# Turning gathered rows with transposing DMAs instead of TensorE in a mixture-of-experts stage

## The edit

From the second pass on, the eight 128x128 blocks of `xg_hl` are turned by eight transposing DMAs from SBUF to SBUF, issued by ScalarE after the third group of GELUs of the pass before; TensorE waits for all eight by a semaphore per buffer. The transposes on TensorE and the copy on ScalarE remain only for the first pass. The rows are split into high and low one group of hidden columns sooner than before.

```diff
--- before.py
+++ after.py
@@ -387,6 +387,7 @@
         w_hi_done, w_lo_done = sem("w_hi_done"), sem("w_lo_done")
 
         xn_done, xg_hi_done, xg_lo_done, xgtr_done, xgT_done = (sem(n) for n in ("xn_done", "xg_hi_done", "xg_lo_done", "xgtr_done", "xgT_done"))
+        turned_in = [sem(f"turned_in{b}") for b in range(2)]
         up_mm, gelu_done, hid_hi, hid_lo, down_mm, y_done = (sem(n) for n in ("up_mm", "gelu_done", "hid_hi", "hid_lo", "down_mm", "y_done"))
         out_stored = [sem(f"out_stored{b}") for b in range(2)]
 
@@ -853,8 +854,18 @@
 
             def rows_hi(t):
                 act.wait_ge(xn_done, t + 1)
-                at_least(act, xgtr_done, t)
+                if t == 1:
+                    act.wait_ge(xgtr_done, 1)
+                if t > 1:
+                    act.wait_ge(turned_in[(t - 1) % 2], 16 * 2 * KC * (t // 2))
                 act.activation(xg_hl[:, 0, :], xn[:, :], ACT.Copy, scale=SCALE).then_inc(xg_hi_done, 1)
+
+            def rows_turn(t):
+                act.wait_ge(xg_lo_done, t + 1)
+                at_least(act, up_mm, FQ * (t - 1))
+                for k in range(2):
+                    for c in range(KC):
+                        act.dma_start(xgT[t % 2][:, k, c, :], xg_hl[:, k, c * P:(c + 1) * P], transpose=True).then_inc(turned_in[t % 2], 16)
 
             def rows_T(t):
                 act.wait_ge(xgtr_done, t + 1)
@@ -879,13 +890,13 @@
                         act.wait_ge(up_mm, FQ * t + g + 1)
                         at_least(act, hid_lo, FQ * t + g - 1)
                     act.activation(hid[g % 2][:, q, :], bank[g][:, q * P:(q + 1) * P], ACT.Gelu_apprx_tanh, bias=b1_now[:, f:f + 1], scale=UNSCALE).then_inc(gelu_done, 1)
-                    if f == 2 * FQ - 1 and t + 1 < SLOTS_MOE:
+                    if f == FQ - 1 and t + 1 < SLOTS_MOE:
                         rows_hi(t + 1)
+                    if f == 3 * FQ - 1 and t + 1 < SLOTS_MOE:
+                        rows_turn(t + 1)
                     if q == FQ - 1 and t < len(LATE_HI):
                         for c in LATE_HI[t].get(g, ()):
                             late_high(c)
-                if t + 1 < SLOTS_MOE:
-                    rows_T(t + 1)
                 if t < len(LATE_HI):
                     for c in LATE_HI[t].get(FQ, ()):
                         late_high(c)
@@ -1373,7 +1384,7 @@
                     if t + 1 < SLOTS_MOE:
                         if g == 0:
                             rows_xn(t + 1)
-                        if g == 2:
+                        if g == 1:
                             rows_lo(t + 1)
                     if t < len(LATE_LO):
                         for c in LATE_LO[t].get(g, ()):
@@ -1569,7 +1580,10 @@
                     pe.wait_ge(w_lo_done, PARTS * KC)
                 else:
                     pe.wait_ge(slot_w1, t)
-                pe.wait_ge(xgT_done, t + 1)
+                if t == 0:
+                    pe.wait_ge(xgT_done, 1)
+                else:
+                    pe.wait_ge(turned_in[t % 2], 16 * 2 * KC * ((t + 1) // 2))
                 for f in range(FC):
                     g, q = f // FQ, f % FQ
                     if q == 0:
@@ -1589,8 +1603,6 @@
                         pe.wait_ge(hid_lo, FQ * t + f // FQ + 1)
                     for i, (s, w) in enumerate(((0, w2_hi), (0, w2_lo), (1, w2_hi))):
                         ins = pe.matmul(bank[4 + t % 2], hidT[:, s, f, :], w[:, f, :], start=(f == 0 and i == 0), stop=(f == FC - 1 and i == 2))
-                    if f == FC // 2 and t + 1 < SLOTS_MOE:
-                        row_transposes(t + 1)
                 ins.then_inc(down_mm, 1)
```

## What the kernel has to compute

```python
def ffn(x, router_w, w1, b1, w2, b2):
    ctx = jnp.cumsum(x, axis=1) / denom
    probs = softmax(einsum('bsd,de->bse', ctx, router_w))
    idx = argmax(probs)
    gate = take_along_axis(probs, idx[..., None])
    y = zeros_like(x)
    for e in range(E):
        h = gelu(einsum('bsd,df->bsf', x, w1[e]) + b1[e])
        y_e = einsum('bsf,fd->bsd', h, w2[e]) + b2[e]
        y = y + onehot[..., e:e + 1] * y_e
    return gate * y

x = x + gat(layernorm(x), adj, W_seq, a1, a2, W_out, b_out)
x = x + ffn(layernorm(x)[None], router_w, w1, b1, w2, b2)[0]
```

## Baseline

| | |
|---|---|
| time, median of 3 runs | 1087.32 us (1086.49 to 1089.72) |
| profiled execution, own time | 1084.0 us |
| its span in the trace | 1082.3 us |
| TensorE (matmul) busy | 992.8 us, 92% |
| VectorE busy | 752.2 us, 70% |
| ScalarE busy | 685.4 us, 63% |
| granted TensorE clock, mean | 0.97 |

### One profiled run, no edit

How to read it: one execution, slowest core, us unless ns; L and a number is a source line. 1 busy time by engine, 2 the same in 40 slices (tenths; PEclk the granted TensorE clock), 3 DMA queues, 4 the chain that set the end, 5 groups by cost and what they waited for, 6 DMA issues and landing times.

```text
span 1082.3 us, 38338 instructions
## 1 busy us (share of the span) xinstructions
PE 992.8 (92%) x17326; PEld 826.4 (76%) x17326; DVE 752.2 (70%) x1153; ACT 685.4 (63%) x765; POOL 77.8 (7%) x96
## 2 busy tenths in 40 slices
PE   4897789999998999899979965999999999999996
PEld 2566789999998999899956655677767776777674
DVE  5996799999999999999999976453323332333232
ACT  4897999999998999889838762333322332233221
POOL 5220000000000000000000002121000100110000
PEclk9999999999999999999989976999999999999998
DMA  7684423533344333543146868761000102673700
GB/s 290 239 294 108 160 91 121 188 129 120 120 163 154 119 120 134 183 158 120 42 176 228 271 184 327 286 245 41 21 21 21 41 21 111 241 263 125 314 11 21
DMA packets 49383, 162.88 MB, mean 150 GB/s; under 512 B 14978, under 2 KB 15234, under 8 KB 41284
## 3 DMA queue, kind: packets, MB, share of 16 engines
q1 hardware_dynamic: 43860, 141.80, 36.5%
q0 software_dynamic: 5360, 18.63, 4.8%
HBM read 117.54 MB, written 42.88 MB: 148 GB/s over the span
## 4 chain that ended last, share of the span: by engine, by line
PE 51%; DVE 3%; issue 2%; DMA 1%; ACT 0%; POOL 0%; DVEq 0%; POOLq 0%; ACTq 0%
PE psum L1579 18%; PE psum L1591 17%; PE psum L1523 4%; PE psum L1458 4%; PE psum L1459 2%; PE psum L1471 2%; PE psum L1531 1%; PE psum L1559 1%; PE psum L1504 1%; PE psum L1512 1%; DMA out_dram<-y_sb,to_now 0%; DMA xg<-x_dram,from_now 0%; PE psum L1521 0%; DVE lo_hot L1256 0%; DVE gm L1081 0%
## 5 line engine op out<-in xcount | busy, mean ns | idle before, releaser
L804 ACT ACTIVATE gm<-s1row,steep_bias 128x2048 int8<-128x2048 f32 x200 | 381.8, 1988 | 18.0 <-PE psum L1459 16.0
L1458 PE MATMUL psum<-bda,gm 128*128 128x99 bf16 x4096 | 325.0, 209 | 23.5 <-DVE gm L1081 15.0
L1458 PEld LDWEIGHTS psum<-bda,gm 128*128 128x128 fp8e4 x4096 | 319.4, 97 | 23.4 <-DVE gm L1081 16.9
L1459 PE MATMUL psum<-bdt,gm 128*128 128x66 f16 x3072 | 246.6, 194 | 1.1 <-issue 1.1
L1459 PEld LDWEIGHTS psum<-bdt,gm 128*128 128x128 fp8e4 x3072 | 240.0, 98 | 0.9 <-issue 0.9
L1579 PEld LDWEIGHTS psum<-xgT,wall 128*128 128x128 f16 x3648 | 206.7, 98 | 5.7 <-issue 1.4
L1579 PE MATMUL psum<-xgT,wall 128*128 128x128 f16 x3648 | 208.3, 220 | 1.2 <-DVE wall L1121 1.2
L881 ACT ACTIVATE hid<-psum,b_all 128x128 f32<-128x128 f32 x304 | 86.7, 368 | 191.8 <-PE psum L1579 191.8
L1591 PE MATMUL psum<-wall,hidT 128*128 128x512 f16 x912 | 202.9, 379 | 0.0
L1591 PEld LDWEIGHTS psum<-wall,hidT 128*128 128x128 f16 x912 | 87.7, 98 | 98.9
L1081 DVE TENSOR_TENSOR gm<-gm,adj 128x1024 int32<-128x1024 int32 x96 | 114.6, 1219 | 10.5 <-ACT gm L804 7.6
(11 more groups left out here) (227 smaller groups left out, 1087.8 us busy)
## 6 DMA issues: line engine op xcount, KB each, us to landing
wall<-wsp SPq DMA_DIRECT2D x16, 2048.0 KB, 12.2
stage<-in_L_ffn_w_dram SPq DMA_DIRECT2D x28, 1024.0 KB, 7.5
wsp<-pre_hl SPq DMA_DIRECT2D x40, 512.0 KB, 3.6
adj_in<-in_adj_dram SPq DMA_DIRECT2D x16, 1024.0 KB, 5.1
s1row<-s_dram SPq DMA_DIRECT2D x14, 1024.0 KB, 4.7
wsp<-wall SPq DMA_DIRECT2D x16, 512.0 KB, 7.3
x_in<-in_x_dram SPq DMA_DIRECT2D x16, 256.0 KB, 5.8
px<-in_x_dram SPq DMA_DIRECT2D x16, 256.0 KB, 3.1
```

What stands on the lines that cost most here:

```text
L804: act.activation(gm[j], s1row[h % 2][:, :], ACT.Relu, bias=steep_bias[:, j, h:h + 1], scale=STEEP).then_inc(step_ready, 1)
L1458: pe.matmul(sums[:, it, 0:WB], gm[j][:, it * P:(it + 1) * P].bitcast(fp8), src_a[:, j, :], start=False, stop=(j == NT - 1), skip_group_che ...
L1459: ins = pe.matmul(sums[:, it, WB:WB + WD], small[:, it * P:(it + 1) * P].bitcast(fp8), src_t[:, j, :], start=False, stop=(j == NT - 1), sk ...
```

## A guess before measuring

The prediction took TensorE to bound the expert stage: 1087.3 us, less 7.9 us for transposes removed from 18 passes, plus 1 us of waiting beside weight reloads, gives 1080.4 us, range 1077 to 1124.

## Measured

The edit cost 10.0% of the run time.

The changed kernel takes 1196.08 us (median of 4 runs, 1193.23 to 1199.5) against 1088.52 us before in the same comparison: a ratio of 1.1002, 95% interval 1.0971 to 1.1034, or 107.6 us more. The profiled execution took 1197.53 us, its span is 1195.8 us. Busy TensorE is 86% of the span instead of 92%, the mean granted clock 0.934.

A forecast was written before the change was run, and what follows sets the result against it.

The forecast's parts named there:

- What bounds the stage: Expert stage: TensorE's matmuls run without a gap; eight row transposes cost 0.44 us per pass, 7.9 us over 18 passes.
- The slack of ScalarE: Ahead of the last GELUs: issues can start at 845.97, ScalarE must be free by 852.9; 6.9 us, 0.86 per issue.
- The price of one issue: Transposing DMA issue on ScalarE: somewhat more than the plain 0.43 us on SyncE, still under 0.86 us.
- the sign of the whole forecast: Whole kernel: chance of faster 0.51, within 0.3% 0.12, slower 0.37.
- the slow case: Issues of 1.1 us hold ScalarE until 854.8; TensorE waits 1.9 us per pass, 26 us more, 1113 us; slower: chance 0.37.
- The landing: Turned rows there near 853.8, needed at 857.7; 1 us of waiting in all for passes sharing DMA engines with reloads.
- The earlier split of the rows: On ScalarE: splitting the rows sooner delays it by under 1 us, inside its slack.

## Afterwards

### Why the prediction was wrong

**The main cause.** Eight transposing DMAs cost ScalarE's instruction queue 10.7 us per pass, ahead of the last four GELUs of the pass, which have to start within 6.9 us if TensorE is not to wait for their result. TensorE stands still 4.3 us on average in each of 18 passes (77.6 us), and in 17 of them the 12 matmuls behind are slow (32.3 us in all), in one pass read by stretches with the clock at its lower level of 1.2 GHz. With the DMAs replaced by plain copies of the same length on ScalarE (10.9 us) and TensorE turning the rows as before, the kernel took 1179.6 us against 1088.9; with half of the DMAs (5.0 us) TensorE waited for no GELU in the usual pass.

**What bounds the stage: right.** The forecast read that TensorE works without a gap and that the transposes cost 0.44 us of a pass, 7.9 us in all. With half of the transposes moved to DMAs, a usual pass became 0.23 us shorter (21.53 to 21.30 us). With all moved nothing is earned: TensorE reaches its wait sooner, and waits that much longer.

**The slack of ScalarE: right.** It was worked out as 6.9 us, from the moment the third GELU group ends to the moment the fourth must start. In the changed kernel the last GELUs came 10.71 us behind the third group and TensorE waited 3.92 us, so the wait begins at 6.8 us. With plain copies on ScalarE in place of the DMAs, holds of 8.51 and 10.90 us gave waits of 1.04 and 3.42 us, so there it begins at 7.5 us; in those two kernels TensorE still did its transposes ahead of the wait, 0.44 us of the difference. With half of the DMAs, a hold of 5.00 us gave no wait.

**The price of one issue: this step failed.** The forecast took 0.43 us from a plain DMA and guessed "somewhat more, still under 0.86 us". The transposing issue takes 1.265 us in the median, three times the plain one. No row of the kernel before had such an issue, so the estimate had no floor under it, and the sign of the whole forecast hung on whether it was well above or below 0.86 us. By the forecast's own sum, 10.7 us of hold minus 6.9 us of slack is a wait of 3.8 us, and 18 x (3.8 - 0.44) = 60 us more make 1148 us, already outside the stated range; the trace shows waits of 3.4 to 5.2 us in 17 passes and 7.2 in the first. The Trainium skill, DMA: Bandwidth & Descriptors, section "Issuing engines are not separate DMA queues", says that DMAs started by different engines run on the same 16 DMA engines and interleave, and that what a further engine saves is the sequencer's time for starting one, "usually small relative to the DMA itself". The trace differs on the second part here: one issue takes 1.265 us, half of the 2.5 us to its landing.

**The clock: missing from the sum, and from the slow case.** The case of a slower kernel was priced by the wait alone, at 1.1 us per issue and 1113 us. Even with the measured waits a sum without the clock ends 32 us short. In one pass of the changed kernel the granted clock was 1.00 before the wait and 0.51 behind it; with the wait filled by matmuls without use, the down-projection's busy time went back from 235.2 to 203.1 us and the kernel from 1196.1 to 1177.9 us. The Trainium skill, TensorE: Matmul & The Clock Gate, section "What's actually happening", describes a gate on the clock that is set by how busy the engine has been recently. The trace agrees, 0.51 after 3.9 us of standing still.

**The landing: right for the usual pass, too small for the loaded ones.** One landing takes 2.5 us, so the turned rows are there in time. The forecast allowed 1 us in all for passes that share the DMA engines with weights. With four of the eight DMAs left, where ScalarE's hold no longer hides it, TensorE waited 21.8 us for landings in four passes and the kernel took 1116.3 us instead of about 1084.5; with the reload cut to a sixteenth of its bytes the three waits at reloads vanished and it took 1098.5 us. In the changed kernel one wait of 3.9 us is left of this, and some issues last up to 3.7 us. That the later GELUs cover the other landings is argued from the traces: they put off the next up-projection.

**The earlier split of the rows: right.** It was forecast to cost nothing. Alone in the kernel before it makes no difference (1086.2 us against 1086.6, ratio 0.9996, 0.9979 to 1.0013).

What was not tried: the eight issues behind the last GELUs, or on another engine's queue. The kernel with 32 copies on ScalarE and the changed one are 16.5 us apart in their medians. How this divides is read only from the two profiled executions, whose expert stages are 22.0 us apart: 14.0 us more of waits, 9.1 more in the groups of 12 matmuls behind them, 3.9 more of idle time ahead of the up-projections, 2.9 of slower up-projections, less the 7.9 us of transposes saved. One reason for the longer waits stands in the traces: eight issues last up to 13.7 us, in the first pass beside the weight loads, where 32 copies last 10.9 us. No run separates the other parts.

### What to carry to other kernels

A DMA that leaves the busiest engine still costs the queue that issues it: multiply the issue time of that kind of DMA by the count, and hold it against the slack of the next instruction on that queue that someone waits for. Where no row shows that kind of issue, the forecast is a coin toss around the slack, and its range must hold the case beyond it, the clock that falls in the wait included. Small transfers with a deadline should also be checked in the passes where bulk weights move: here they took 9.5 us to land there, and 2.5 elsewhere.

### What the runs showed of the hardware that was not expected

- A transposing DMA of a 128x128 fp16 block from SBUF to SBUF holds ScalarE's queue for 1.265 us (1.12 to 3.75), lands in 2.5 us in the median, and in up to 15.8 us in the first pass, where the DMA engines are 92% busy (674 to 700 us). The 144 of them made 23040 packets for 4.74 MB, 160 packets each:

```profile
q10 hardware_dynamic: 23040, 4.74, 2.2%
```

- The clock does not fall behind every wait of the same length. With 32 copies on ScalarE in place of the DMAs, TensorE stood still for 3.42 us in 14 passes; the 12 matmuls behind took 2.76 us in four of them and 4.1 to 4.5 us in ten. In the changed kernel one pass kept full speed after 3.86 us. With 25 copies, one pass was slow after 1.96 us (4.45 us) and one was not after 1.86 us.
